# Cross attention on one core: projection pieces and loads re-laid, score maxima taken three visits ahead in two reads

## What was changed

Five things change together.

- VectorE reads a round's banks as two and then one, each with its own semaphore; TensorE's third tile waits for the second signal, the first two tiles for the first.
- `LEAD` goes from 2 to 3 visits and `NEG_AT` from 15 to 14; one V piece more (`V_EARLY` 9) is made ahead of its batch, and the prologue makes one more V piece and one more round.
- The pieces are re-laid: Q and K stand first in groups 0 and 1, the OUT pieces behind them.
- SyncE's queue: the stack loads come ahead of packing and of the stores of the output.
- The next batch's context is loaded in halves, each as soon as its last K piece has been split.

```diff
-HEADS_IN_TURN = (0, 2, 1, 3)
+HEADS_IN_TURN = (2, 0, 3, 1)
-LEAD = 2
+LEAD = 3
-V_EARLY = 8
+V_EARLY = 9
-NEG_AT = 15
+NEG_AT = 14
@@ work_plan, group 0 and 1 (piece, parts, then (visit, parts))
     put(0, ("Q", 2), 3, (0, 3))
-    put(0, ("V", 8), 4, (1, 4))
-    put(0, ("V", 9), 4, (2, 2), (3, 2))
-    put(0, ("V", 10), 4, (4, 2), (5, 2))
-    put(0, ("V", 11), 4, (6, 2), (7, 2))
-    put(0, ("V", 12), 4, (8, 1), (9, 3))
-    put(0, ("K", 3, 0), 4, (10, 1), (11, 1), (12, 2))
-    put(0, ("K", 3, 1), 4, (13, 3), (14, 1))
+    put(0, ("K", 3, 0), 4, (1, 3), (2, 1))
+    put(0, ("K", 3, 1), 4, (3, 1), (4, 1), (5, 2))
+    put(0, ("V", 9), 4, (6, 1), (7, 1), (8, 2))
+    put(0, ("V", 10), 4, (9, 3), (10, 1))
+    put(0, ("V", 11), 4, (11, 2), (12, 2))
+    put(0, ("V", 12), 4, (13, 4))
+    put(1, ("Q", 3), 3, (0, 3))
+    put(1, ("K", 4, 0), 4, (1, 3), (2, 1))
+    put(1, ("K", 4, 1), 4, (3, 1), (4, 1), (5, 2))
     if not first:
-        put(1, ("OUT", 0), 4, (0, 1), (1, 3))
...
-        put(1, ("OUT", 3), 4, (6, 1), (7, 1), (8, 2))
-    put(1, ("Q", 3), 3, (9, 3))
-    put(1, ("K", 4, 0), 4, (10, 1), (11, 1), (12, 2))
-    put(1, ("K", 4, 1), 4, (13, 3), (14, 1))
+        put(1, ("OUT", 0), 4, (6, 2), (7, 2))
...
+        put(1, ("OUT", 3), 4, (12, 1), (13, 3))
@@ groups 2 to 4: five V and K pieces each where there were four or five, V now 0 to 8, in visits 1 to 13
-SCALE_AT = (1, 0, 1, 1, 1)
+SCALE_AT = (2, 2, 1, 1, 1)
@@ PRO_PLAN
-PRO_PLAN += [(("V", 6), ALL, 1), (("NEG", 0), ALL, 0), (("V", 7), ALL, 2)]
+PRO_PLAN += [(("V", 6), ALL, 1), (("NEG", 0), ALL, 0), (("V", 7), ALL, 2), (("V", 8), ALL, 1)]
@@ SyncE, body
                     if g == 0 and not first:
+                        if b > 1:
+                            sp.wait_ge(out_stored, (b - 1) * QT * 16)
                         sp.dma_start(xres[:, :, :], ...)
                     if group_no:
                         normalise(group_no - 1)
-                    if g == 1:
-                        if not first:
-                            for t in range(QT):
-                                store_out(b - 1, t, number(("OUT", t)))
-                        pack(group_no - 1, 0, None if first else number(("OUT", QT - 1)))
-                    elif group_no:
-                        pack(group_no - 1, (g - 1) % NG, None)
                     if group_no + 2 < B * NG:
                         slot_free(group_no + 2)
                         load_k(group_no + 2)
                         store_q(group_no + 2)
                         load_q(group_no + 2)
-                    if g == 2 and not first:
-                        sp.wait_ge(out_stored, b * QT * 16)
+                    if group_no and g != 1:
+                        pack(group_no - 1, (g - 1) % NG, None)
                     if group_no + 3 < B * NG:
                         store_k(group_no + 3)
+                    if g == 1:
+                        pack(group_no - 1, 0, None if first else number(("OUT", QT - 1)))
+                        if not first:
+                            for t in range(QT):
+                                store_out(b - 1, t, number(("OUT", t)))
@@ TensorE
+            def begin_third(n, r):
+                taken = n * (ROUNDS - 1) + r - 1 if n else r - 2
+                if taken > 0:
+                    pe.wait_ge(max_third_taken, taken)
...
                     for k in range(BANKS):
+                        if k == BANKS - 1:
+                            begin_third(n, r)
                         max_tile(n, r, k)
@@ VectorE, take_max, rounds 1 to 16
-                dve.wait_ge(max_scores, n * EXPS + SIDES + r * BANKS)
...
-                    scores = round_place(n, r)[:, :, :]
-                nc.vector.reduce_max(out_at, scores, AX.X).then_inc(max_taken, 1)
+                i, place = (r - 1) * BANKS, round_place(n, r)
+                flat = tile_max[:, i // (SIDES * CHUNKS), :, :].rearrange("p k s -> p (k s)")
+                at = i % (SIDES * CHUNKS)
+                dve.wait_ge(max_scores, count - 1)
+                nc.vector.reduce_max(flat[:, at:at + 2], place[:, 0:2, :], AX.X).then_inc(max_taken, 1)
+                dve.wait_ge(max_scores, count)
+                nc.vector.reduce_max(flat[:, at + 2:at + 3], place[:, 2, :], AX.X).then_inc(max_third_taken, 1)
@@ GpSimd
-            def load_ctx(b):
-                for c in range(CT):
-                    pool.dma_start(ctxt[:, c, :], ctx_t[b, c * 128:(c + 1) * 128, :]).then_inc(ctx_next_loaded, 16)
+            def load_ctx(b, c):
+                for ct in range(CT):
+                    chunk = lambda a: a.rearrange("p (f c n) -> p f c n", f=2, c=2)[:, :, c, :]
+                    pool.dma_start(chunk(ctxt[:, ct, :]), chunk(ctx_t[b, ct * 128:(ct + 1) * 128, :])).then_inc(ctx_next_loaded, 16)
...
-                            if piece == ("K", 4, 1) and not last:
-                                load_ctx(b + 1)
+                            if piece[1] == NG - 1 and not last:
+                                load_ctx(b + 1, piece[2])
```

More of the change, by code:

```diff
@@ L78, in work_plan @@
     put(0, ("Q", 2), 3, (0, 3))
-    put(0, ("V", 8), 4, (1, 4))
-    put(0, ("V", 9), 4, (2, 2), (3, 2))
-    put(0, ("V", 10), 4, (4, 2), (5, 2))
-    put(0, ("V", 11), 4, (6, 2), (7, 2))
-    put(0, ("V", 12), 4, (8, 1), (9, 3))
-    put(0, ("K", 3, 0), 4, (10, 1), (11, 1), (12, 2))
-    put(0, ("K", 3, 1), 4, (13, 3), (14, 1))
+    put(0, ("K", 3, 0), 4, (1, 3), (2, 1))
[4 more added lines that the diff above has]
+    put(0, ("V", 12), 4, (13, 4))
     put(0, ("IP", 2), 1, (16, 1))
+    put(1, ("Q", 3), 3, (0, 3))
+    put(1, ("K", 4, 0), 4, (1, 3), (2, 1))
+    put(1, ("K", 4, 1), 4, (3, 1), (4, 1), (5, 2))
     if not first:
-        put(1, ("OUT", 0), 4, (0, 1), (1, 3))
-        put(1, ("OUT", 1), 4, (2, 1), (3, 1), (4, 2))
-        put(1, ("OUT", 2), 4, (5, 4))
-        put(1, ("OUT", 3), 4, (6, 1), (7, 1), (8, 2))
-    put(1, ("Q", 3), 3, (9, 3))
-    put(1, ("K", 4, 0), 4, (10, 1), (11, 1), (12, 2))
-    put(1, ("K", 4, 1), 4, (13, 3), (14, 1))
+        put(1, ("OUT", 0), 4, (6, 2), (7, 2))
+        put(1, ("OUT", 1), 4, (8, 1), (9, 3))
+        put(1, ("OUT", 2), 4, (10, 2), (11, 2))
+        put(1, ("OUT", 3), 4, (12, 1), (13, 3))
     put(1, ("IP", 3), 1, (16, 1))
@@ L102, in work_plan @@
     if not last:
[L103 to L106, removed]
-        put(3, ("Q", 5), 3, (0, 3))
[L108 to L112, removed]
+        put(2, ("V", 0), 4, (2, 1), (3, 1), (4, 2))
+        put(2, ("K", 5, 0), 4, (5, 2), (6, 1), (7, 1))
+        put(2, ("V", 1), 4, (8, 1), (9, 3))
+        put(2, ("K", 5, 1), 4, (10, 1), (11, 1), (12, 2))
+        put(2, ("V", 2), 4, (13, 4))
+        put(3, ("Q", 5), 3, (0, 3))
+        put(3, ("V", 3), 4, (1, 3), (2, 1))
+        put(3, ("K", 6, 0), 4, (3, 1), (4, 1), (5, 2))
+        put(3, ("V", 4), 4, (6, 1), (7, 1), (8, 2))
+        put(3, ("K", 6, 1), 4, (9, 3), (10, 1))
+        put(3, ("V", 5), 4, (11, 1), (12, 1), (13, 2))
         put(3, ("IP", 5), 1, (14, 1))
         put(4, ("Q", 6), 3, (0, 3))
[L115 to L119, removed]
+        put(4, ("V", 6), 4, (1, 3), (2, 1))
+        put(4, ("K", 7, 0), 4, (3, 1), (4, 1), (5, 2))
+        put(4, ("V", 7), 4, (6, 1), (7, 1), (8, 2))
+        put(4, ("K", 7, 1), 4, (9, 3), (10, 1))
+        put(4, ("V", 8), 4, (11, 1), (12, 1), (13, 2))
         put(4, ("IP", 6), 1, (14, 1))
@@ L289, in cross_attention @@
         max_taken = sem("max_taken")
+        max_third_taken = sem("max_third_taken")
         neg_step = sem("neg_step")
@@ L553, in work @@
                     if piece[1] == 0 and begins(turn):
-                        pe.wait_ge(ctx_next_loaded, (b + 1) * CT * 16)
+                        pe.wait_ge(ctx_next_loaded, (b + 1) * 2 * CT * 16)
                     v_piece(piece[1], range(turn[0], turn[1]))
@@ L743, in _ @@
             pe.wait_ge(max_taken, B * NG * ROUNDS)
+            pe.wait_ge(max_third_taken, B * NG * (ROUNDS - 1))
             pe.wait_ge(work_empty, len(PRO) + FIRST_WORK + (B - 2) * LOOP_WORK + len(work_order(False, True)))
@@ L894, in take_max @@
             def take_max(n, r):
-                dve.wait_ge(max_scores, n * EXPS + SIDES + r * BANKS)
+                count = n * EXPS + SIDES + r * BANKS
                 if r == 0:
[L897 to L902, removed]
-                    scores = round_place(n, r)[:, :, :]
-                nc.vector.reduce_max(out_at, scores, AX.X).then_inc(max_taken, 1)
+                    dve.wait_ge(max_scores, count)
+                    nc.vector.reduce_max(tile_max[:, :, CHUNKS, :].rearrange("p q s -> p s q"),
+                                         max_bank[:, 0:SIDES, :].rearrange("p s (q k) -> p s q k", k=TAIL), AX.X).then_inc(max_taken, 1)
+                    return
+                i, place = (r - 1) * BANKS, round_place(n, r)
[3 more added lines that the diff above has]
+                nc.vector.reduce_max(flat[:, at:at + 2], place[:, 0:2, :], AX.X).then_inc(max_taken, 1)
```

(3 more changed lines are left out.)

## The computation

```python
q = _split_heads(hidden_states @ w_q, HEADS)          # 8 x 20 x 512 x 16
k = _split_heads(text @ w_k, HEADS)                   # 8 x 20 x 1593 x 16
v = _split_heads(text @ w_v, HEADS)
out_text = _merge_heads(_sdpa(q, k, v))               # softmax(q k^T / 4) v
k_ip = _split_heads(ip_h @ w_k_ip, HEADS)             # 8 image tokens
v_ip = _split_heads(ip_h @ w_v_ip, HEADS)
out_ip = _merge_heads(_sdpa(q, k_ip, v_ip, mask=mask_ip))
out = (out_text + IP_SCALE * out_ip) @ w_out + b_out + residual
```

## Where the time went without the edit

| | |
|---|---|
| median of 3 runs | 2131.28 us |
| the profiled execution, its own time | 2132.55 us |
| its span in the profile | 2130.7 us |
| mean granted TensorE clock | 0.952 |
| TensorE matmuls busy | 1921.7 us, 90% |
| VectorE busy | 1291.3 us, 61% |
| ScalarE busy | 1203.1 us, 56% |
| GpSimd busy | 301.9 us, 14% |
| chain that ended last | PE 60%, DVE 22%, DMA 9%, SyncE's queue 4% |
| VectorE's reads of the maxima (L904) | x672, 1159.6 us |
| TensorE's idle time before the maximum tiles (L602) | 97.4 us |

### One profiled run, no edit

How to read it: one execution, slowest core, us unless ns; L and a number is a source line. 1 busy time by engine, 2 the same in 40 slices (tenths; PEclk the granted TensorE clock), 3 DMA queues, 4 the chain that set the end, 5 groups by cost and what they waited for, 6 DMA issues and landing times.

```text
span 2130.7 us, 42231 instructions
## 1 busy us (share of the span) xinstructions
PE 1921.7 (90%) x17944; PEld 755.6 (35%) x17944; DVE 1291.3 (61%) x1025; ACT 1203.1 (56%) x2364; POOL 301.9 (14%) x356
## 2 busy tenths in 40 slices
PE   6888999979999799988999789998999989999777
PEld 2333333323333234333333333333333333343222
DVE  5665665646656566556666476565665656656650
ACT  0265666646655466555666466554665546665564
POOL 4001111121101111111110111102110121111000
PEclk9998999989999899999999899998999989999897
DMA  8405344254433533344333533335344253334201
GB/s 223 78 22 130 65 78 79 64 135 69 73 76 63 139 69 77 65 111 105 62 73 66 129 73 66 75 69 138 61 83 80 61 140 71 68 73 88 46 9 40
DMA packets 93229, 175.56 MB, mean 82 GB/s; under 512 B 37937, under 2 KB 62386, under 8 KB 89202
## 3 DMA queue, kind: packets, MB, share of 16 engines
q1 hardware_dynamic: 86066, 144.55, 34.5%
q0 software_dynamic: 5536, 27.67, 3.8%
q10 hardware_dynamic: 1440, 0.66, 0.1%
HBM read 117.75 MB, written 48.82 MB: 78 GB/s over the span
## 4 chain that ended last, share of the span: by engine, by line
PE 60%; DVE 22%; DMA 9%; SPq 4%; issue 3%; ACT 2%; ACTq 1%; POOLq 0%; POOL 0%
DVE tile_max L904 19%; PE max_bank L602 17%; PE pv_bank L654 14%; PE work_bank L480 7%; PE work_bank L513 7%; PE exp_bank L638 6%; DMA q_stack<-neg_rows 4%; PE work_bank L491 2%; PE work_bank L529 2%; DMA scratch_q<-q_parts 2%; DMA q_stack<-scratch_q 2%; PE max_bank L613 1%; ACT probs L815 1%; SPq L364 1%; SPq L367 1%
## 5 line engine op out<-in xcount | busy, mean ns | idle before, releaser
L904 DVE TENSOR_REDUCE tile_max<-max_bank 128x3 f32<-128x1536 f32 (+1 forms) x672 | 1159.6, 1726 | 726.0 <-PE max_bank L602 625.4
L815 ACT ACTIVATE probs<-exp_bank 128x512 f32<-128x512 f32 x1920 | 1007.7, 598 | 560.6 <-PE exp_bank L638 559.1
L602 PE MATMUL max_bank<-k_stack,q_stack 48*128 48x512 f32 x1896 | 471.6, 471 | 97.4 <-DVE tile_max L904 82.3
L654 PE MATMUL pv_bank<-probs,v_ones 128*17 128x512 f32 x3840 | 536.7, 622 | 0.0
L638 PE MATMUL exp_bank<-q_stack,k_stack 50*128 50x512 f32 x1920 | 425.3, 410 | 28.2 <-DMA q_stack<-neg_rows 26.8
L602 PEld LDWEIGHTS max_bank<-k_stack,q_stack 48*128 48x128 f32 x1896 | 191.2, 188 | 488.2 <-DVE tile_max L904 446.7
L638 PEld LDWEIGHTS exp_bank<-q_stack,k_stack 50*128 50x128 f32 x1920 | 244.5, 190 | 98.3 <-DMA q_stack<-neg_rows 35.4
L480 PE MATMUL work_bank<-ctxt,wk 128*32 128x400 f32 x2560 | 262.2, 513 | 14.3 <-DMA ctxt<-in_ctx_t 11.2
L513 PE MATMUL work_bank<-wv,ctxt 128*32 128x320 f32 x3072 | 247.6, 438 | 0.8 <-ACT vip L755 0.5
L1049 POOL TENSOR_TENSOR k_parts<-k_full,zero 128x400 fp32r<-128x400 f32 x80 | 68.2, 852 | 759.8 <-ACT k_full L755 754.7
L513 PEld LDWEIGHTS work_bank<-wv,ctxt 128*32 128x32 f32 x3072 | 91.3, 110 | 155.0 <-issue 86.8
(11 more groups left out here) (90 smaller groups left out, 675.5 us busy)
## 6 DMA issues: line engine op xcount, KB each, us to landing
k_stack<-scratch_k SPq DMA_DIRECT2D x240, 200.0 KB, 6.0
scratch_k<-k_parts SPq DMA_DIRECT2D x80, 400.0 KB, 4.7
ctxt<-in_ctx_t POOLq DMA_DIRECT2D x28, 800.0 KB, 9.5
q_stack<-scratch_q SPq DMA_DIRECT2D x240, 64.0 KB, 2.3
scratch_q<-q_parts SPq DMA_DIRECT2D x80, 128.0 KB, 6.6
r_wide<-scratch_r SPq DMA_DIRECT2D x40, 256.0 KB
o_t<-o_sum SPq DMA_DIRECT2D x160, 32.0 KB, 2.0
xres<-in_x SPq DMA_DIRECT2D x8, 640.0 KB, 6.7
```

The lines of the kernel that those rows point to most:

```text
L602: nc.tensor.matmul(round_place(n, r)[:, k, :], exact(q_stack[stack, slot, c, t * 128:(t + 1) * 128]), exact(k_stack[stack, slot, c, chunk ...
L654: last = nc.tensor.matmul(pv_bank[h * 32:h * 32 + VW, :], v_ones[:, v_slot(b, kt), head * VW:(head + 1) * VW], p, start=(kt == 0), stop=(k ...
L815: nc.scalar.activation(dst, exp_bank[:, at % BANKS, :], ACT.Exp, scale=SCALE).then_inc(probs_ready, 1)
L904: nc.vector.reduce_max(out_at, scores, AX.X).then_inc(max_taken, 1)
```

## On the chip

The changed kernel took 1981.81 us (median of 4 runs, 1977.98 to 1986.61), the kernel before 2127.79 us: 146 us less by the medians. First the page of the kernel after: span, busy time of each engine, and the chain that ended last.

The account below looks back on a forecast made before the run. TensorE was taken to bound the kernel, busy 44.02 of 45.00 us; savings of 49.5 + 28 + 11 + 20 + 60 = 168 us from 2131 left 1963, rounded to 1965 us, range 1925 to 2020 with 8 chances in 10.

Parts of the forecast that it names:

- I expect all 49.5 us to go: TensorE's seven waits for the query stack, one per batch, vanish with group 2's Q piece at visit 0: 49.5 us.
- The clock, 28 us behind the query waits: TensorE's clock, 0.88 for 33 us behind each of seven query waits, recovers: 4 us each, 28 us more.
- The context, 11 us: TensorE's 11.2 us wait for the context goes, its load starting some ten visits earlier: 11 us.
- The negated rows, 20 of 26.8 us by a visit more: TensorE's waits for the negated maxima's rows shrink with one visit more before their reader: about 20 of 26.8 us.
- The maxima, about 60 of 82.3 us: TensorE's waits for the maxima's banks shrink, two banks being refilled while the third is read: about 60 of 82.3 us.
- The read of one bank: VectorE's read of one bank, estimated from three banks at 1.757 us and two at 1.225 us: about 0.70 us.
- the extra read would not bind: VectorE gets 0.16 us more per round, yet a visit's cycle falls to about 2.0 us, under TensorE's need for most visits.
- The sum: All savings from TensorE's waits, 49.5 + 28 + 11 + 20 + 60 = 168 us; prologue and tail gain nothing.
- The way to a slower kernel: VectorE's second read on the path costs 105 us, SyncE's re-ordered transfers stall another group: 2205 us; slower, chance 0.02.

## Review

### Why the range held, and which steps missed

The prediction was 1965 us (1925 to 2020), 168 us less; measured were 1981.81 us, 146 us less. The direction and the range held. Two things made the time, and two runs separate them: VectorE's two reads alone in the kernel before gave 65 us (2061.66 us), all the rest without them 79 us (2047.63 us). In that rest the core is group 1's query and key pieces ahead of its output pieces, with the stack loads first on SyncE's queue and GpSimd's scaling later: these alone in the kernel before gave 92.5 us (2037.85 us), the largest of all the parts run. That is more than the 79 us of the whole rest: another part of it, the context loaded earlier, costs 44 us in the changed kernel. The other parts, the lead of three visits among them, were not run alone.

- **"I expect all 49.5 us to go" of the waits for the query stack: the step that failed.** 32.5 us stayed, again one wait in each of seven batches. The re-ordered pieces would have done it: with the three parts alone the wait was 0.3 us. But the same change loads the next batch's context earlier and in halves, beside the store of the query parts; from the store's issue to the reload's it then took 23.3 us (8.3 us before), with the DMA engines 0.95 busy. With the context held back until that store had landed, it took 12.2 us, the waits were 6.0 us in all and the kernel took 1938.04 us, 44 us under the changed one. The prediction was right that the queries' transfer stood beside the context's in the kernel before: there it was the reload, 7.7 us from issue to reader against 4.4 us after. It counted the context's earlier start as a gain and did not ask what it would meet.
- **The clock, 28 us behind the query waits: the size came near, in part by luck.** TensorE's busy time, for the same matmuls, fell by 36.9 us (1921.7 to 1884.8) though seven query waits were left. Part of it came from waits on which the prediction had put no clock: with the two reads alone, the query waits at 51.7 us, the busy time fell by 15.7 us (to 1906.0). In the kernel with the three parts alone, where the query waits are gone, the middle (700 to 1400 us) ran at a clock of 1.00, against 0.96 before.
- **The context, 11 us: wrong.** The one wait of 11.2 us lies in the prologue, for the first batch, and is 11.4 us after. It was one wait, and a load repeated in seven batches would hardly make just one.
- **The negated rows, 20 of 26.8 us by a visit more.** All went, but not by that visit: in the changed kernel with the rows sent at visit 15 again, where the kernel before sent them, 0.5 us of waits were left and the time was 1990.56 us, not told apart from the changed kernel. The keys' store held back as well (1994.39 us) brought back 2.3 us of waits. It was then issued 4.9 us ahead of the rows, against 1.9 us before, so that run does not settle it. What had made the rows late is open; 16 of the 18 waits of the kernel before stand where the residual's load or the keys' store was issued within 0.6 us of the rows.
- **The maxima, about 60 of 82.3 us.** The wait fell by 66 us. Of it, 28 us go with the other parts of the change (54.1 us of waits are left with one read of three banks), 38 us with the two reads. The read of one bank was put at 0.70 us and took 0.681. That the extra read would not bind held: in a kernel that differs in nothing else the wait fell from 82.3 to 31.4 us and the time by 65 us.
- **The sum.** In the two traces the three waits give 17 (queries), 66 (maxima) and 27 us (rows), 110 us, and the clock 37 us; predicted were 49.5, 60 and 20 us, 11 us for the context and 28 us for the clock, 168 us. The shortfall of 21 us is the 32.5 us of query waits that stayed and the context's 11 us, partly made good by clock, maxima and rows, which gave some 22 us more than predicted. That the total lies in the range is thus owed in part to errors that went opposite ways.
- **The way to a slower kernel** (VectorE's extra time on the path, the stack's wait in another group) did not come: VectorE went from 22% to 7% of the chain, and there were seven waits for the stack, as before. Its price was also a little off: 0.16 us times 640 rounds is 102 us and not 105.

### What to carry to other kernels

A wait of the binding engine costs more than its length when the clock falls behind it: with the query and key pieces first, 62 us fewer waits (49.2 of them for the query stack) went with 36.2 us less busy time of TensorE for the same matmuls. The rate is not fixed: with the two reads alone it was 15.7 us beside 51 us of bank waits. When a large transfer is moved ahead in time, look for the short one that it will now run beside; here the order of the pieces and of SyncE's queue gained 92.5 us alone, and moving the context's load cost 44 us that one semaphore wait gave back. Where three buffers are drained in one read, two reads with two signals let the producer refill the first while the last is read; here it paid 65 us though the consumer does more work.

### What the runs showed of the hardware

- Two reads in a row on VectorE overlap in the records: the second starts 1.15 us after the first, which takes 1.23 us. So VectorE's busy time rose by 40.5 us (1291.3 to 1331.8), although the durations of its maximum reads rose by 94 us (774.4 + 430.3 + 49.0 against 1159.6); an overlap of 0.08 us in 632 pairs makes 51 of the 54 us between them. Put back to one read, VectorE was busy 36 us less and not the 95 us less that had been expected from the durations.

```profile
944.08 1.23 DVE L915 TENSOR_REDUCE tile_max<-max_bank 128x2 f32<-128x1024 f32 x1 [0.76 <-PE max_bank L608]
945.23 0.68 DVE L917 TENSOR_REDUCE tile_max<-max_bank 128x1 f32<-128x512 f32 x1
```

- A store of 256 KB of query parts took, from its issue to the issue of what waits for it, 8.3 us in the kernel before, 12.2 us with the context held back, and 23.3 us with 3.2 MB of context issued around it; all three stand behind 1.2 MB of key loads. The 12.2 us go with the new order of SyncE's queue: the median over all groups is 7.4 us in the kernel before, 7.4 us with the two reads alone and 12.0 us with the context held back. Which transfer in that order does it no run tests.
- The issue of the two row loads by ScalarE took 2.5 us in the kernel before in each group where SyncE had issued the keys' store of 800 KB 1.9 us ahead (2.54 us at 1102.08 us), and 1.3 us where that store was issued 0.4 us behind them, or 3.2 us or more ahead (the first group, in the prologue, aside: 1.9 us).
